# Four layers on one core: GpSimd sums two tiles per add in the attention, TensorE's order is dealt anew, and two products of layer 2 move to GpSimd

## The chip, the cores and the metric

The kernel runs on one core of a Trainium2 chip. The metric is the device time of one launch in microseconds (us); the kernel before took 6111.14 us (median of three runs, 6108.68 to 6115.98). The engines are named as the profile names them: PE is TensorE (its weight loads are PEld), DVE is VectorE, ACT is ScalarE, POOL is GpSimd, SP issues most DMAs.

## The reference, cut to what matters

The input x is 4 x 128 x 64 x 64 (batch, channel, height, width) in float32. Four layers follow each other; the change touches the first (layer 0) and the third (layer 2).

```python
# layer 0: group norm, then attention over the 4096 positions of an image, 4 heads of 32 channels
xn = group_norm(x, gn_w, gn_b)
q, k, v = split(einsum('oc,bchw->bohw', qkv_w, xn) + qkv_b)        # (b, head, 32, 4096) each
attn = softmax(einsum('bhcd,bhce->bhde', q, k) * C ** -0.5)        # 4096 x 4096 per head
out = einsum('bhde,bhce->bhcd', attn, v)
x = einsum('oc,bchw->bohw', proj_w, out) + proj_b[None, :, None, None] + xn
# layer 1: a 3x3 convolution of signs, batch norm, a leaky activation
# layer 2: per window of 64 positions a selective scan, d_in = 256, 16 states
def step(h, (d_t, B_t, C_t, x_t)):
    h = exp(d_t[:, :, None] * A) * h + (d_t * x_t)[:, :, None] * B_t[:, None, :]
    return h, einsum('nds,ns->nd', h, C_t)
y = (ys + xc * D) * silu(z)
x = y @ W_out + b_out + x
# layer 3: linear attention and a small MLP
```

## The kernel before

All of x stays in SBUF as 128 channels x 16384 positions. The layers run one after the other, each with a program of its own for every engine, in an order that is written out by hand; semaphores alone hold the engines together.

**Attention.** For each image (4) and head (4) the 4096 queries are taken in 8 chunks of 512: 128 chunks in all. In a chunk, PE makes 32 score tiles of 128 keys x 512 queries (`tile_scores`, L569), in float16 splits, into three PSUM banks. ACT turns each into probabilities (L509), in float32, in a ring `probs` of 16 tiles. The tiles go three ways at once: PE multiplies them with the values in eleven "slots" (`slot`, L582 and L583). Slots 0 to 9 take three tiles each: the three 32-wide value products go to three column groups of the array, and in the fourth a column of ones sums the third tile of the slot, so that two tiles of three still need summing for the softmax's denominator. That sum is POOL's: `SUMMED` holds the 22 tiles concerned, and POOL adds them one by one, 128x512 each, into `prob_sums` (L371): 21 adds in a chain, each waiting for the one before. Slot 10, the last, takes tiles 30 and 31 and, in the column of ones, POOL's finished sum; so it waits for POOL's last add (`sum_done`, L577). When it is through, ACT copies the four sums out of PSUM (`copy_sums`, L491), PE adds them up (`finish`, L589), ACT makes the reciprocal (L495, L497), and DVE scales (L426).

Beside this, PE makes for the next chunk the scores once more, 32 matmuls into a ring of four banks (L549, the "max" entries), and DVE reduces each to its maximum (L399). After the 32nd, DVE forms the negated row maximum in two float16 columns (L414, L416, L418), PE transposes them (L564), and DVE copies them beside the queries (L420); the next chunk's first scores wait for that copy (`m_ready`). Chunks of heads 0 to 2, and of head 3 where another image follows, also prepare the next head's queries and keys (`prep`, L558, then `split_high` on ACT and `split_low` on DVE). Chunks of head 3 also project (L592).

A few tables set where all this stands: within a chunk `e` counts score tiles 0 to 31. `slot_at` names the slots that PE issues after tile e, `slot_late` those of the chunk before that it issues at tile e of the next chunk (-1: ahead of tile 0), `peaks` the number of max entries after each tile, and `COPY`, `RECIP`, `HI`, `FIN`, `NUM`, `PROJ`, `ADD`, `PREP`, `LO` the tile after which each of the other steps stands on its engine. ACT, ahead of every fourth tile, waits until slots and sums have read the places in the ring that it fills next (`slot_of`, `last_of`).

**Layer 2** (`mamba`) runs over 32 chunks of 512 positions. A chunk has 16 units: eight pairs of states (`SG` = 2 states at a time) times two halves of the 256 inner channels. In unit v, DVE multiplies the B row with delta x into PSUM (`l_h_in`, L1151, 128x1024) and scans over it (`l_state`, L1158); ACT has made the decays (L1090); POOL multiplies the states with the C row (`l_state_c`, L1193), and PE adds the result up in PSUM (L974). States, decays and POOL's products each have a ring of four buffers. After the scan of unit 1, DVE gates the result of the chunk before (`gate`, L1139), which waits for PE's additions of all its 16 units. POOL also does four elementwise steps for the next chunk's delta, at units 8, 10, 11 and 12 (L1176, L1179, L1183, L1186); ACT copies the last of them, delta times x, into PSUM (L1078) at unit 15 for the next chunk's products. SP fetches the B and C rows, eight loads of 1 MB a chunk. PE projects out with a one-row matmul for the bias (L978), and ACT writes the result back (L1082).

## Time and profile before

| what | us |
|---|---|
| timed runs, median of 3 | 6111.14 |
| the profiled execution's own time | 6114.66 |
| its span, first to last instruction | 6112.8 |
| attention, first to last add of POOL | about 115 to 3848 |
| layer 2 | about 4020 to 5903 |
| PE / DVE / POOL / ACT busy in the span | 5535.4 / 5191.9 / 4962.7 / 4386.8 |
| TensorE clock granted, mean | 0.969 |

How to read it: the span holds two long stages, in which different engines are short of time, so the busy shares of the whole span say little, and each stage is looked at by itself. In both stages the same chunk repeats, so a time per chunk times the number of chunks is the time of the stage. A row that sums up a line gives the number of instructions, the time in which any of them ran, the mean of one, and the idle time of the engine just ahead of them with what ended it. Spans of matmuls overlap; their starts tell more than their lengths.

### The profile page before, as it was taken

The page shows a single profiled execution, that of the slowest core. Times are in us where ns is not written, and L with a number is a line of the kernel's source. Part 1 is how long each engine was busy: PE and PEld are TensorE (multiplying, and loading weights), DVE is VectorE, ACT ScalarE, POOL GpSimd, SP SyncE. Part 2 cuts the span into 40 slices and gives each one's busy share as a digit, 9 for nine tenths or more (in the row PEclk, how much of TensorE's full clock was granted, in tenths as well). Part 3 has the DMA queues.
Part 4 walks back from the last instruction along what each step waited for, and adds up shares of the span by engine and source line. Part 5 has one row for each costly group of instructions (what it writes and reads, how often), then busy time and mean ns, then how long its engine had stood idle before and what let it go on. Part 6 is the DMA issues. An engine that isn't in the chain of part 4 may idle for free. (4 is left out here: it accounts for less than half of the span.)

```text
span 6112.8 us, 97915 instructions
## 1 busy us (share of the span) xinstructions
PE 5535.4 (91%) x25004; PEld 1894.2 (31%) x25004; DVE 5191.9 (85%) x6554; ACT 4386.8 (72%) x6914; POOL 4962.7 (81%) x3376
## 2 busy tenths in 40 slices
PE   5999999999999999999999999678888888888868
PEld 2222232222232222232222222233333333333335
DVE  7888887888888888888788887479999999999986
ACT  3888877888877788878788877566666666666633
POOL 2999988999988999989899999167878778787751
PEclk8999999999999999999999999789999999999999
DMA  1000000000000000000000000034444444444421
GB/s 67 0 1 1 0 1 1 1 1 0 1 1 0 1 1 0 1 1 0 1 1 0 1 1 0 4 122 143 143 145 145 142 143 144 145 145 142 142 73 56
DMA packets 80501, 293.39 MB, mean 48 GB/s; under 512 B 6725, under 2 KB 8560, under 8 KB 79728
## 3 DMA queue, kind: packets, MB, share of 16 engines
q1 hardware_dynamic: 78988, 289.68, 13.9%
q8 instruction: 115, 1.88, 0.1%
q14 instruction: 146, 1.20, 0.1%
q10 hardware_dynamic: 1252, 0.64, 0.0%
HBM read 279.81 MB, written 10.49 MB: 47 GB/s over the span
## 5 line engine op out<-in xcount | busy, mean ns | idle before, releaser
L371 POOL TENSOR_TENSOR prob_sums<-prob_sums,probs 128x512 f32<-128x512 f32 x2560 | 3261.2, 1274 | 276.0 <-ACT probs L509 79.3
L399 DVE TENSOR_REDUCE block_max<-ring 128x1 f32<-128x512 f32 x4096 | 2571.7, 685 | 463.9 <-PE ring L549 446.4
L509 ACT ACTIVATE probs<-scores,qk_scale 128x512 f32<-128x512 f32 x4096 | 2522.9, 687 | 604.0 <-PE scores L569 593.7
L1193 POOL TENSOR_TENSOR l_state_c<-l_state,l_bc_rows 128x1024 f32<-128x1024 f32 x512 | 1204.6, 2362 | 381.8 <-DVE l_state L1158 381.8
L582 PE MATMUL out_acc<-probs,v_tiles 128*32 128x512 f32 x8192 | 1418.2, 602 | 76.1 <-POOL prob_sums L371 74.6
L569 PE MATMUL scores<-q_stack,k_stack 98*128 (+1 forms) x4096 | 1422.4, 383 | 39.5 <-DVE q_stack L420 21.3
L549 PE MATMUL ring<-k_stack,q_stack 96*128 96x512 f16 x4096 | 1407.1, 384 | 7.4 <-DVE k_stack L410 7.2
L583 PE MATMUL out_acc<-probs,ones_sq 128*1 128x512 f32 x2560 | 1242.9, 591 | 0.0
L1158 DVE TENSOR_TENSOR_SCAN l_state<-l_decay,l_h_in 128x1024 f32<-128x1024 f32 x512 | 1170.2, 2285 | 16.7
L974 PE MATMUL l_y_acc<-l_state_c,l_ident 128*128 128x512 f32 x2048 | 1007.4, 629 | 172.3 <-POOL l_state_c L1193 172.3
L1090 ACT ACTIVATE l_decay<-l_delta,l_A 128x504 f32<-128x504 f32 x1024 | 668.3, 706 | 345.7 <-DVE l_state L1158 193.5
L569 PEld LDWEIGHTS scores<-q_stack,k_stack 98*128 98x128 f16 x4096 | 377.5, 98 | 1047.9 <-ACT probs L509 614.2
L1151 DVE TENSOR_TENSOR l_h_in<-l_bc_rows,l_delta_x 128x1024 f32<-128x1024 f32 x512 | 628.4, 1227 | 28.8 <-ACT l_delta_x L1078 10.0
L549 PEld LDWEIGHTS ring<-k_stack,q_stack 96*128 (+1 forms) x4096 | 389.7, 98 | 777.3 <-issue 402.8
L974 PEld LDWEIGHTS l_y_acc<-l_state_c,l_ident 128*128 128x128 f32 x2048 | 388.9, 198 | 762.8 <-issue 397.4
L582 PEld LDWEIGHTS out_acc<-probs,v_tiles 128*32 128x32 f32 x8192 | 248.7, 108 | 445.2 <-issue 172.2
L933 PE MATMUL l_front<-l_x_norm,conv_wt 128*128 128x512 f32 x512 | 236.7, 605 | 5.5 <-DVE l_x_norm L1134 5.2
L371 POOL TENSOR_TENSOR prob_sums<-probs 128x512 f32<-128x512 f32 x128 | 163.2, 1275 | 93.8 <-ACT probs L509 93.8
L583 PEld LDWEIGHTS out_acc<-probs,ones_sq 128*1 128x1 f32 x2560 | 145.6, 82 | 230.8 <-issue 230.8
L1176 POOL TENSOR_TENSOR l_log_rest<-l_log_rest,l_exp_abs 128x1024 f32<-128x1024 f32 x32 | 75.6, 2363 | 159.0 <-ACT l_log_rest L1067 159.0
L420 DVE CAST q_stack<-ring 2x512 f32 (+1 forms) x128 | 89.2, 697 | 123.5 <-PE ring L564 123.5
L486 ACT ACTIVATE k_stack<-ring,qk_b 32x512 f32 (+1 forms) x256 | 174.2, 680 | 3.3
(222 smaller groups left out, 3945.3 us busy)
## 6 DMA issues: line engine op xcount, KB each, us to landing
l_bc_rows<-l_bc_dram SPq DMA_DIRECT2D x256, 1024.0 KB, 5.3
x_all<-in_x SPq DMA_DIRECT2D x4, 2048.0 KB, 15.2
out<-out_tile SPq DMA_DIRECT2D x32, 256.0 KB, 2.0
l_bc_dram<-l_bc_rank SPq DMA_DIRECT2D x32, 64.0 KB, 4.9
conv_wt<-in_l_wt SPq DMA_DIRECT2D x1, 576.0 KB, 22.7
conv_wr<-in_l_wr SPq DMA_DIRECT2D x1, 576.0 KB, 4.2
qk_w<-in_qk_w ACTq DMA_DIRECT2D x1, 256.0 KB
l_w_in<-in_l_w_in SPq DMA_DIRECT2D x1, 256.0 KB
```

The lines of the kernel that those rows point to most:

```text
L371: nc.gpsimd.tensor_tensor(PA[:, q, :], src(0) if i == 0 else PA[:, q, :], src(e), ALU.add).then_inc(sum_done, 1)
L399: nc.vector.reduce_max(M8[:, n % DT, n // DT:n // DT + 1], bank, AX.X).then_inc(free, 1)
L509: nc.scalar.activation(P[:, j % NP, e % 2, :], S[:, e % SBANKS, :], ACT.Exp, scale=t.qk_scale[:, 1:2]).then_inc(exp_done, 1)
L549: m = nc.tensor.matmul(bank, QS[nh % 2][0:96, bass.ds(nc_ * CH + (n % DT) * 128, 128)], KS[nh % 2][0:96, (n // DT) * CH:(n // DT + 1) * CH ...
L569: m = nc.tensor.matmul(S[:, e % SBANKS, :], KS[h % 2][0:98, e * 128:(e + 1) * 128], QS[h % 2][0:98, cols(c)], start=True, stop=True)
L582: nc.tensor.matmul(O[HD * g:HD * g + HD, :], VS[:, h, e + g, :], prob(e + g), start=first, stop=(k == SLOTS - 1 - g // 2))
L583: nc.tensor.matmul(O[96:97, :], t.ones[:, 0:1], PA[:, q, :] if final else prob(e + 2), start=first, stop=final).then_inc(pv_done, 1)
L974: m = nc.tensor.matmul(PY[:, v % DH, :], ident[:], HC[:, v % RING, k, :], start=False, stop=(v // DH == GR - 1 and k == SG - 1))
L1090: e = nc.scalar.activation(by_token(DA[:, v % RING, k, :])[:, :, 1:], by_token(DEL[:, q, v % DH, :])[:, :, 1:], ACT.Exp, scale=Am[:, n:n + 1])
L1151: nc.vector.tensor_tensor(HB[:], rows, DTX[:, h, :].unsqueeze(1).to_broadcast([128, SG, CH]), ALU.mult).then_inc(hb_done, 1)
L1158: nc.vector.tensor_tensor_scan(flat(HS[:, v % RING]), flat(DA[:, v % RING]), flat(HB[:]), 0.0, ALU.mult, ALU.add).then_inc(scanned, 1)
L1193: nc.gpsimd.tensor_tensor(HC[:, v % RING], HS[:, v % RING], rows, ALU.mult).then_inc(hc_done, 1)
```

## The change

Attention: `prob_sums` becomes two tiles wide. POOL's first instruction adds tiles 0, 1 to tiles 3, 4, both at once (128x1024); then tiles 6, 7, and so on: eight such adds, two single ones for tiles 15 and 16 (which do not lie side by side in the ring), one that folds the two halves, and two single adds for tiles 30 and 31. That makes 13 instructions in place of 21. Each still waits for the one before. The tables that place the other engines' steps are changed: slots 0 to 7 now stand in four groups and slot 8 ahead of the next chunk's tile 0, slots 9 and 10 together after its tile 5; the max entries, and the places of the copy, the reciprocal, the preparation, the finish and the projection, are dealt anew.

Layer 2: the products of units 5 and 9 are made by POOL (after its own work of units 2 and 6) into a buffer of their own in SBUF, from the same rows and from delta x as it lies in SBUF; DVE scans these two units from that buffer. ACT waits for both before it overwrites delta x. The bias of the output is added by ACT as it writes back, and the one-row matmul goes.

```diff
-SUMMED = [e for e in range(ET) if e % 3 != 2 or e >= 3 * (SLOTS - 1)]
-ADDS = len(SUMMED) - 1
+PAIRED = [e for e in range(3, 3 * (SLOTS - 1), 3) if e % (2 * NP) != 2 * NP - 1]
+SINGLE = [e + k for e in range(3, 3 * (SLOTS - 1), 3) if e not in PAIRED for k in range(2)]
+EARLY = sorted([(e, 2) for e in PAIRED] + [(e, 1) for e in SINGLE])
+FINAL = list(range(3 * (SLOTS - 1), ET))
+ADDS = len(EARLY) + 1 + len(FINAL)
...
-        slot_at = {9: (0, 1), 16: (2,), 18: (3, 4), 22: (5,), 25: (6,), 29: (7, 8)}
-        slot_late = {-1: (9,), 4: (10,)}
...
-        COPY, RECIP, HI = 4, 6, 15
-        FIN, NUM, PROJ, ADD, PREP, LO = 7, 8, 10, 12, 13, 18
+        slot_at = {8: (0, 1), 16: (2, 3), 20: (4,), 24: (5,), 28: (6, 7)}
+        slot_late = {-1: (8,), 5: (9, 10)}
+        peaks = (2, 0, 1, 1, 2, 0, 2, 2, 2, 1, 1, 2, 0, 1, 1, 1, 0, 1, 3, 1, 0, 1, 0, 3, 0, 1, 3, 0, 0, 0, 0, 0)
+        COPY, RECIP, HI = 5, 13, 2
+        FIN, NUM, PROJ, ADD, PREP, LO = 12, 15, 17, 19, 3, 5
...
+                    tiles = lambda e, k: P[:].rearrange("p n k c -> p (n k) c")[:, e % (2 * NP):e % (2 * NP) + k, :]
+                    pool.wait_ge(pv_done, pv.value())
+                    for i, (e, k) in enumerate(EARLY):
+                        pool.wait_ge(exp_done, ex.value(e + k))
+                        if i > 0:
+                            pool.wait_ge(sum_done, sm.value(i))
+                        half = slice(0, 2) if k == 2 else slice((e - 3) % 3, (e - 3) % 3 + 1)
+                        nc.gpsimd.tensor_tensor(PA[:, q, half, :], tiles(0, 2) if i == 0 else PA[:, q, half, :], tiles(e, k), ALU.add).then_inc(sum_done, 1)
+                    pool.wait_ge(sum_done, sm.value(len(EARLY)))
+                    nc.gpsimd.tensor_tensor(PA[:, q, 0, :], PA[:, q, 0, :], PA[:, q, 1, :], ALU.add).then_inc(sum_done, 1)
+                    for i, e in enumerate(FINAL):
                         pool.wait_ge(exp_done, ex.value(e + 1))
...
+AHEAD = {2: 5, 6: 9}
...
-                nc.tensor.matmul(PF[:, 0, :], out_b[:], ones_row[:], start=True, stop=False)
...
-                nc.scalar.copy(windows(X[:, cols(n)]), by_window(PF[:, 0, :])).then_inc(added, 1)
+                nc.scalar.activation(windows(X[:, cols(n)]), by_window(PF[:, 0, :]), ACT.Identity, bias=out_b[:, 0:1]).then_inc(added, 1)
...
+                    fed = HX if v in AHEAD.values() else HB
+                    if fed is HB:
+                        dve.wait_ge(scanned, scn.value())
+                        rows = ROWS_BC[:, g % RING, 0].rearrange("p (k t) -> p k t", k=SG)
+                        nc.vector.tensor_tensor(HB[:], rows, DTX[:, h, :].unsqueeze(1).to_broadcast([128, SG, CH]), ALU.mult).then_inc(hb_done, 1)
...
-                    nc.vector.tensor_tensor_scan(flat(HS[:, v % RING]), flat(DA[:, v % RING]), flat(HB[:]), 0.0, ALU.mult, ALU.add).then_inc(scanned, 1)
+                    nc.vector.tensor_tensor_scan(flat(HS[:, v % RING]), flat(DA[:, v % RING]), flat(fed[:]), 0.0, ALU.mult, ALU.add).then_inc(scanned, 1)
...
+            def product_ahead(u):
+                g, h = u // DH, u % DH
+                pool.wait_ge(bc_loaded[g % RING], bcl[g % RING].value(16 * (g // RING + 1)))
+                pool.wait_ge(dx_done, dxd.value())
+                rows = ROWS_BC[:, g % RING, 0].rearrange("p (k t) -> p k t", k=SG)
+                nc.gpsimd.tensor_tensor(HX[:], rows, REST[:, h, :].unsqueeze(1).to_broadcast([128, SG, CH]), ALU.mult).then_inc(ahead_done, 1)
```

What that does to the order is seen at three places. First, PE at the start of a chunk (`scores` are the score tiles, `ring` the max entries, `out_acc` a slot). Before, from the third score tile on, up to the last slot, the one that reads `prob_sums`, and what follows it:

```order
189 L568 ISA
190 L569 MATMUL scores<-q_stack,k_stack 128x512
191 L539 ISA
192 L549 MATMUL ring<-k_stack,q_stack 128x512
193 L568 ISA
194 L569 MATMUL scores<-q_stack,k_stack 128x512
195 L539 ISA
196 L549 MATMUL ring<-k_stack,q_stack 128x512
197 L577 ISA
198 L582 MATMUL out_acc<-probs,v_tiles 32x512 x2
199 L583 MATMUL out_acc<-prob_sums,ones_sq 1x512
200 L568 ISA
```

and now, from tile 5 on:

```order
199 L579 MATMUL scores<-q_stack,k_stack 128x512
200 L589 ISA
201 L592 MATMUL out_acc<-probs,v_tiles 32x512 x3
202 L593 MATMUL out_acc<-probs,ones_sq 1x512
203 L587 ISA
204 L592 MATMUL out_acc<-probs,v_tiles 32x512 x2
205 L593 MATMUL out_acc<-prob_sums,ones_sq 1x512
206 L578 ISA
207 L579 MATMUL scores<-q_stack,k_stack 128x512
```

The last slot has moved from tile 4 to tile 5 and has slot 9 directly ahead of it. Second, DVE in units 4 to 6 of layer 2's first chunk, where a product (`l_h_in`) and a scan (`l_state`) took turns; now:

```order
2232 L1167 TENSOR_TENSOR l_h_in<-l_bc_rows,l_delta_x 128x1024
2233 L1177 SCALAR_TENSOR_TENSOR l_state<-l_decay,l_h_in 128x1024
2234 L1177 SCALAR_TENSOR_TENSOR l_state<-l_decay,l_h_in_ahead 128x1024
2235 L1167 TENSOR_TENSOR l_h_in<-l_bc_rows,l_delta_x 128x1024
2236 L1177 SCALAR_TENSOR_TENSOR l_state<-l_decay,l_h_in 128x1024
```

Unit 5's scan follows unit 4's directly and reads the new buffer. Third, POOL in the same chunk, which before had no `l_h_in_ahead`:

```order
1005 L1221 TENSOR_TENSOR l_state_c<-l_state,l_bc_rows 128x1024 x3
1006 L1213 TENSOR_TENSOR l_h_in_ahead<-l_bc_rows,l_log_rest 128x1024
1007 L1221 TENSOR_TENSOR l_state_c<-l_state,l_bc_rows 128x1024 x4
1008 L1213 TENSOR_TENSOR l_h_in_ahead<-l_bc_rows,l_log_rest 128x1024
1009 L1221 TENSOR_TENSOR l_state_c<-l_state,l_bc_rows 128x1024 x2
1010 L1196 TENSOR_TENSOR l_log_rest<-l_log_rest,l_exp_abs 128x1024
1011 L1221 TENSOR_TENSOR l_state_c<-l_state,l_bc_rows 128x1024 x2
```

The two new products stand behind the state products of units 2 and 6, ahead of POOL's work for the next chunk's delta.

## Rows read from the trace of the kernel before

**Rows 1.** Busy us of each engine in a chunk of head 1, of head 3, and layer 2

```profile
core 0: us, PE busy (x) PEld busy (x) DVE busy (x) ACT busy (x) POOL busy (x), PEclk, DMA share, GB/s
2021.13:2049.55 28.42, 27.70 (x159) 8.22 (x158) 23.96 (x41) 23.93 (x40) 26.68 (x23) 1.00 0.01 2
865.15:894.42 29.27, 28.59 (x161) 8.68 (x160) 25.21 (x41) 23.28 (x39) 26.65 (x22) 1.00 0.00 1
4020.00:5900.00 1880.00, 1622.91 (x3392) 628.39 (x3392) 1843.33 (x1084) 1228.12 (x1823) 1485.92 (x636) 0.95 0.42 142
```

**Rows 2.** Groups by line: xcount | busy us, mean ns | idle before us <-releasers

```profile
L371 POOL TENSOR_TENSOR prob_sums<-prob_sums,probs 128x512 f32<-128x512 f32 x2560 | 3261.2, 1274 | 276.0 <-ACT probs L509 79.3 <-POOL prob_sums L371 0.9
L509 ACT ACTIVATE probs<-scores,qk_scale 128x512 f32<-128x512 f32 x4096 | 2522.9, 687 | 604.0 <-PE scores L569 593.7 <-POOL prob_sums L371 3.7
L1193 POOL TENSOR_TENSOR l_state_c<-l_state,l_bc_rows 128x1024 f32<-128x1024 f32 x512 | 1204.6, 2362 | 381.8 <-DVE l_state L1158 381.8
L1158 DVE TENSOR_TENSOR_SCAN l_state<-l_decay,l_h_in 128x1024 f32<-128x1024 f32 x512 | 1170.2, 2285 | 16.7
L1151 DVE TENSOR_TENSOR l_h_in<-l_bc_rows,l_delta_x 128x1024 f32<-128x1024 f32 x512 | 628.4, 1227 | 28.8 <-ACT l_delta_x L1078 10.0
```

**Rows 3.** POOL in order of time, that chunk of head 1: start, us, xcount [idle before]

```profile
2021.13 1.27 POOL L371 TENSOR_TENSOR prob_sums<-probs 128x512 f32<-128x512 f32 x1
2026.70 22.89 POOL L371 TENSOR_TENSOR prob_sums<-prob_sums,probs 128x512 f32<-128x512 f32 x17 [0.25 <-ACT probs L509]
2049.55 1.28 POOL L371 TENSOR_TENSOR prob_sums<-probs 128x512 f32<-128x512 f32 x1
```

**Rows 4.** ACT in order of time, the start of that chunk

```profile
2022.37 0.59 ACT L491 COPY out_sums<-out_acc 97x512 f32<-97x512 f32 x1 [0.26 <-PE out_acc L583]
2024.54 0.59 ACT L495 ACTIVATE recip_rows<-ring 32x512 f32<-32x512 f32 x1 [0.41 <-PE ring L589]
2025.81 1.84 ACT L509 ACTIVATE probs<-scores,qk_scale 128x512 f32<-128x512 f32 x3
```

**Rows 5.** PE in order of time, in and just behind the chunks of head 1

```profile
2005.15 0.38 PE L569 MATMUL scores<-q_stack,k_stack 98*128 98x512 f16 x1
...
2007.31 0.39 PE L569 MATMUL scores<-q_stack,k_stack 98*128 98x512 f16 x1
...
2008.83 0.38 PE L569 MATMUL scores<-q_stack,k_stack 98*128 98x512 f16 x1
2009.05 0.38 PE L549 MATMUL ring<-k_stack,q_stack 96*128 96x512 f16 x1
2009.36 0.63 PE L582 MATMUL out_acc<-probs,v_tiles 128*32 128x512 f32 x3
...
2010.35 0.39 PE L569 MATMUL scores<-q_stack,k_stack 98*128 98x512 f16 x1
...
2049.64 0.62 PE L582 MATMUL out_acc<-probs,v_tiles 128*32 128x512 f32 x2 [0.55 <-POOL prob_sums L371]
```

**Rows 6.** Single lines: xcount: duration ns min/median/max, first and last start, form

```profile
L371 POOL TENSOR_TENSOR prob_sums<-prob_sums,probs x2560: 1261/1270/3194, 117.6 to 3846.7; 128x512 f32<-128x512 f32 x197
L418 DVE SCALAR_TENSOR_TENSOR max_cols<-row_max,max_cols x128: 165/167/1216, 111.5 to 3813.1; 128x4 f16<-128x4 f32 x128
L452 DVE COPY xn_batch<-x_all x3: 2873/2890/2892, 793.8 to 2670.4; 128x4096 f32 x3
L1139 DVE TENSOR_TENSOR l_y_gated<-l_y_acc,l_z_silu x32: 1198/1198/1224, 4082.7 to 5903.2; 128x1024 f32<-128x1024 f32 x32
```

**Rows 7.** Layer 2 in order of time, the end of one chunk: POOL, PE, DVE

```profile
5012.47 6.98 POOL L1193 TENSOR_TENSOR l_state_c<-l_state,l_bc_rows 128x1024 f32<-128x1024 f32 x3
5019.50 1.98 PE L974 MATMUL l_y_acc<-l_state_c,l_ident 128*128 128x512 f32 x4 [0.32 <-POOL l_state_c L1193]
5021.08 2.29 DVE L1158 TENSOR_TENSOR_SCAN l_state<-l_decay,l_h_in 128x1024 f32<-128x1024 f32 x1
5023.28 1.20 DVE L1139 TENSOR_TENSOR l_y_gated<-l_y_acc,l_z_silu 128x1024 f32<-128x1024 f32 x1
```

More of the change, by code:

```diff
@@ L284, in attention @@
         rows = lambda h: slice(HD * h, HD * h + HD)
[L285 removed]
+        taken_by = [(e, i + 1) for i, (e, _) in enumerate(EARLY)] + [(e, len(EARLY) + 2 + i) for i, e in enumerate(FINAL)]
+        last_of = lambda p: max([1] + [i for e, i in taken_by if e // 2 <= p])
         slot_of = lambda p: (2 * p + 1) // 3
[L287 to L291 removed]
+        slot_at = {8: (0, 1), 16: (2, 3), 20: (4,), 24: (5,), 28: (6, 7)}
[3 more added lines that the diff above has]
+        FIN, NUM, PROJ, ADD, PREP, LO = 12, 15, 17, 19, 3, 5
         def ring(h, c, more):
@@ L582, in slot @@
                     nc.tensor.matmul(O[HD * g:HD * g + HD, :], VS[:, h, e + g, :], prob(e + g), start=first, stop=(k == SLOTS - 1 - g // 2))
-                nc.tensor.matmul(O[96:97, :], t.ones[:, 0:1], PA[:, q, :] if final else prob(e + 2), start=first, stop=final).then_inc(pv_done, 1)
+                nc.tensor.matmul(O[96:97, :], t.ones[:, 0:1], PA[:, q, 0, :] if final else prob(e + 2), start=first, stop=final).then_inc(pv_done, 1)
             def finish(lay, e, h, c):
@@ L977, in project_out @@
             def project_out(n):
-                nc.tensor.matmul(PF[:, 0, :], out_b[:], ones_row[:], start=True, stop=False)
-                nc.tensor.matmul(PF[:, 0, :], ident[:], windows(X[:, cols(n)]).rearrange("p h n w -> p n h w"), start=False, stop=False)
+                nc.tensor.matmul(PF[:, 0, :], ident[:], windows(X[:, cols(n)]).rearrange("p h n w -> p n h w"), start=True, stop=False)
                 for h in range(DH):
@@ L1065, in front @@
                 if v == 10:
+                    if busy:
+                        ahd.n += len(AHEAD)
+                        act.wait_ge(ahead_done, ahd.value())
                     act.wait_ge(plus_done, pls.next())
@@ L1164, in _ @@
             normalise()
-            chunks(dve, chunk, [(rsd, 1), (dtx, 1), (hbd, UNITS), (da, UNITS), (scn, UNITS), (hcf, UNITS),
+            chunks(dve, chunk, [(rsd, 1), (dtx, 1), (hbd, UNITS - len(AHEAD)), (ahd, len(AHEAD)), (da, UNITS), (scn, UNITS), (hcf, UNITS),
                                 (accd, UNITS)] + [(t, 16 * GR // RING) for t in bcl])
@@ L1170, in _ @@
         def _(pool):
-            scn, accf, lsd, lnd, rst, dld = Tally(RING), Tally(), Tally(), Tally(), Tally(), Tally()
+            scn, accf, lsd, lnd, rst, dld, dxd = Tally(RING), Tally(), Tally(), Tally(), Tally(), Tally(), Tally()
+            bcl = [Tally() for _ in range(RING)]
             def softplus(v, q):
@@ L1193, in chunk @@
                     nc.gpsimd.tensor_tensor(HC[:, v % RING], HS[:, v % RING], rows, ALU.mult).then_inc(hc_done, 1)
+                    if v in AHEAD:
+                        product_ahead(AHEAD[v])
                     if more:
                         softplus(v, 1 - q)
+                for t in bcl:
+                    t.n += 16 * GR // RING
             for v in range(UNITS):
                 softplus(v, 0)
-            chunks(pool, chunk, [(scn, UNITS), (accf, UNITS), (lsd, 1), (lnd, 1), (rst, 2), (dld, 1)])
-ZEROED = 6 + RING
+            chunks(pool, chunk, [(scn, UNITS), (accf, UNITS), (lsd, 1), (lnd, 1), (rst, 2), (dld, 1), (dxd, 1)] + [(t, 16 * GR // RING) for t in bcl])
+ZEROED = 5 + RING
 H3 = 8
```

41 lines of the change are left out of this document (18 added, 23 removed).

## The prediction, made before the changed kernel had run

> **What bounds the kernel now.** I read the busy times by stage first, then the groups by line, then one chunk of each stage in order of time, and last the shortest and longest runs of single lines. A chunk of heads 0 to 2 takes 28.42 us, with POOL busy 26.68 and PE 27.70 [rows 1]; PE's figure is inflated, since its matmuls overlap. POOL's 21 adds of 1.27 us start 1.35 us apart (17 of them take 22.89 us [rows 3]), so 21 of them need 28.2: POOL hardly rests. What closes the circle is a loop. POOL's last add ends at 2049.59 (2026.70 + 22.89); PE's last slot starts at 2049.64 and had waited for it [rows 3, 5]. In the chunk of rows 4, ACT copies the sums once that slot is through (2022.37), makes two exponentials, the reciprocal (2024.54), and from 2025.81 the exponential that POOL's fifth add needs; POOL starts it at 2026.70, the only add with an idle time ahead [rows 3, 4]. From there 17 adds follow. One turn is 28.42, of which 22.89 is POOL and some 5.5 PE and ACT. In chunks of head 3, PE has the projection too, and the chunk takes 29.27 with POOL no busier [rows 1]: there PE sets the time.
>
> In layer 2 a chunk takes 58.73 us (31 gates from 4082.7 to 5903.2 [rows 6]) and DVE is busy 1843 of 1880 us; POOL is busy 1486 [rows 1]. DVE's scans have 16.7 us of idle time ahead of all 512 [rows 2]. DVE sets the time, and POOL has about 12 us a chunk free.
>
> **Attention, part by part.** POOL loses eight instructions a chunk. No row has an add of 128x1024. It costs at least a single add, 1.27, and hardly more than two, 2.55; I take the 2.36 us of layer 2's products, of the same size on the same engine [rows 2]. With the 0.08 between chained adds (1.35 less 1.27), eight doubles take 2.44 each and five singles 1.35: 26.2 in place of 28.2. That alone would bring 2 us a chunk, but the loop decides, not POOL's sum, and the order is new.
>
> I lay the new loop from the spacings in rows 5. Narrow matmuls start 0.22 apart (2008.83, 2009.05); the change to a slot takes 0.31 (2009.05, 2009.36); a slot then lasts until 2010.35, 0.99 later; a pair of slots separates its neighbours by 2.16 (2005.15, 2007.31). From the start of the last slot to score tile 6: 0.99. Then tile 6, two max entries, tile 7, two max entries, tile 8, one max entry: seven steps of 0.22 = 1.5. The pair of slots 0 and 1: 2.16. Tile 9, max entry, tile 10: 0.65. Tile 10 starts 5.3 us after the last slot. Its exponential follows 0.42 later (the score's 0.38 and a handover), another 0.15 later because ACT has just begun tile 9's, takes 0.69 [rows 2], and POOL starts 0.2 after its end, as in 2026.70 against 2026.50 [rows 3, 4]: 1.5 in all. That tile is what POOL's third add (tiles 9, 10) waits for, and it comes after POOL has done the first two. From there six doubles (14.6), four singles (5.4) and the last (1.27): 21.3. With 0.05 back to PE the turn is 28.15. Two more ways round, by tile 13 and by tile 15 behind the reciprocal that now stands after tile 13, come to 27.9 to 28.1 by the same steps. So the loop gives up 0.27 us of 28.42, not 2: POOL's part falls from 22.9 to 21.3, but the part through PE and ACT grows from 5.5 to 6.8. With doubles at 2.55 the turn would be 29.3, dearer than before; at 1.27 PE would decide. Heads 0 to 2 have 96 chunks, of which some 90 are like this: 24 us.
>
> PE's own work in a chunk: 64 narrow matmuls 14.0, four pairs of slots 7.8, two single ones 2.2, the preparation 0.9, the finish 1.1, row maxima and slot 8 1.3, and 0.3 of waiting for the row maxima: 27.5. It is below the loop, so the one group of slots less costs or saves nothing there. In head 3 it decides: 27.5 + 0.9 for the projection = 28.4, I take 28.5, since POOL's waits are close: 0.77 us on 28 chunks, 21 us. At the end of each image the new order leaves three slots and the fold over with nothing beside them, where two slots and a single add were left: one slot (0.86) and one add (1.35) later, four times: -9 us. Attention: 24 + 21 - 9 = 36 us less.
>
> ACT's copy, the reciprocal and the splits are moved, not changed; ACT is busy 23.9 of 28.4 and covers them. The split stands after tile 2 now, and ACT there waits for PE's preparation behind tile 3, some 0.5 us; tile 6, which needs tile 3's exponential, comes 0.05 later at most.
>
> **DVE and POOL hold each other up.** L418, four elements wide with both inputs in SBUF, takes 0.17 us, and 1.2 at the longest: just a POOL add [rows 6]. One of POOL's adds takes 3.19 in place of 1.27, where DVE copies a whole image for 2.89 [rows 6]. So whichever comes first makes the other wait. In the attention a double add holds L418 for up to 2.36 in place of 1.27. By the spacings above, the last three max entries start 17.5 us after the last slot; three reductions and the row maximum later, at 20.1, DVE comes to L416 and L418, while POOL is in its add of tiles 24, 25 (19.3 to 21.6): the row maxima come 0.7 late. The next tile 0 is then at 23.5, the last slot could start 4.4 later, at 27.9, and POOL still ends at 28.1. The wait is covered by 0.25.
>
> The Trainium skill, page "SBUF — State Buffer", section "Who interferes with whom", has it as a rule: a DVE instruction with two SBUF inputs contends with a GpSimd instruction that reads SBUF, and the one that issues first keeps the other out for its whole length. The trace agrees where it can show it (L418: 1.2 us against 0.17). The rule speaks against the second part of this change, whose scans read both inputs from SBUF: by it each of them would stop POOL for a whole scan, and layer 2 would gain as in the next paragraph rather than 75 us.
>
> **Layer 2.** DVE loses two products of 1.23 us: 2.45 a chunk. POOL gets two of 2.36. The two scans now read decays and products from SBUF, both, while POOL reads SBUF all the time; before, the products lay in PSUM. No row has so long an instruction of that kind beside POOL. Bounds: nothing, or the whole 2.29 of the scan for POOL and up to 2.36 for DVE. I take the whole, by L418 and the 3.19. From the end of scan 2 (0): POOL does product 2 (to 2.4), the product for unit 5 (4.8) and product 3 (7.1). Scan 4 ends at 7.2, scan 5 starts at once and POOL's product 4 waits until 9.5. Products 4, 5, 6, the one for unit 9, and 7 run to 21.2. Scan 9 could start at 20.3, waits 0.95, and runs to 23.5; POOL waits for it. Product 8 ends at 25.9, and eleven more at 2.33 apart (a third of 6.98 [rows 7]) end at 51.4. PE adds the last one up in 2.0, and the gate can start at 53.5. Before, POOL's last product ended at 5019.45 (5012.47 + 6.98), PE was through at 5021.5 and the gate started at 5023.28, held by DVE's own scan (5021.08 + 2.29) [rows 7]: POOL had 1.8 us to spare. From scan 2 to the next gate it was 58.73 less 4.7 (gate, product, scan) = 54.0 or 54.1. So the gate comes 0.6 earlier, set now by POOL and not by DVE, whose own saving would be 2.45 - 0.95. 0.6 on 31 chunks: 18 us.
>
> POOL's step for delta (unit 12) ends at 44.5 on this line, ACT's copy of it at 45.5, and DVE wants it at 45.7. The loads of rows wait for POOL's products, which are at most 5 us later, and reach DVE several units ahead of use. The bias matmul on PE and the changed write-back on ACT (0.6 either way) cost nothing: ACT is busy 1228 of 1880 us [rows 1].
>
> **Sum.** 36 + 18 = 54 us. The profiled execution took 6114.7; less 54 that is 6060.7. The median of the runs lies 3.5 lower, 0.06%. I say 6058.
>
> **Rivals.** (1) POOL and the scans from SBUF don't hinder each other. For it: no row shows such a scan. Against: L418. Then DVE saves 2.4 a chunk, 75 us in place of 18: 6000. (2) PE's own work becomes the bound in the attention, because handovers in my loop are shorter than I take them (it has eight of about 0.1 to 0.2). Against: the same steps give 28.4 for the loop before. 27.5 on 90 chunks saves 83 in place of 24: 6000. (3) Slower: the row maxima fall behind the next double add. L416 and L418 then come after 21.7 instead of at 20.1, or L418 loses its race with the add that starts 0.08 after the last. POOL is busy until 24.1, the next tile 0 is at 25.8, and the last slot cannot start before 30.2: 1.8 us a chunk above the time before. It decides from 1.6 us of delay on DVE's way there, or from that race. Maximum of L418 shows that such a meeting happens now. In half of the 96 chunks: +86, and without their 12 of gain 6155. (4) It does little: the loop is 0.3 longer than laid, so that heads 0 to 2 gain nothing, and in layer 2 POOL gets in first at unit 4, so that scan 5 waits 2.4: the chunk is 0.8 longer than before, +25. With head 3 and the ends, 6113.
>
> **How the numbers follow.** Forecast 0.45 (alone 6025 to 6095: 0.25 us a chunk either way, and half of layer 2's 18), (1) 0.15, (2) 0.12, (3) 0.13, (4) 0.15. A measurement tells 0.2%, 12 us, from no change: faster means under 6099, slower over 6123. Faster: 0.44 from the forecast, 0.27 from (1) and (2), 0.02 from (4): 0.73. Slower: 0.12 from (3), 0.03 from (4): 0.15. The rest, 0.12, is the same. The range 5975 to 6130 leaves out most of (3) and the edge of (1) with (2).
>
> **What would show it.** First adds of POOL 28.15 us apart in heads 0 to 2 and 28.5 in head 3; doubles of 2.36; POOL idle for about 0.9 ahead of its third add and for longer ahead of its first; L418 held in most chunks, without the last slot waiting for more than POOL. In layer 2, gates 58.1 apart; scans from the new buffer of 2.3 at unit 5 and 3.2 at unit 9, if the waiting is counted in them, and a POOL product of 4.6 beside unit 5. The forecast is wrong if doubles take 2.5 or more, if POOL's products beside those scans stay at 2.36, or if chunks of heads 0 to 2 fall out of step with POOL.

## The result, and the profile after

After takes 6089.23 us (median of 6 runs, 6085.84 to 6089.56), before 6112.72 beside it (6 runs, 6108.68 to 6115.98): ratio 0.9961, interval 0.9948 to 0.9974. So it is faster, by 23.5 us where 54 were forecast, and the two halves came out the other way round. From the first exponential to the last write-back of the attention, before takes 3743.8 us and after 3767.9: 24.0 more, where 36 less were forecast. From there to the end of layer 2's last gate it is 2046.8 and 1998.4: 48.3 less, forecast 18.

What the attention did shows when its chunks are sorted (from the first exponential of a chunk to that of the next; sums in us). The last two columns are two kernels of the experiments, told below.

| chunks | before | after | maxima in PSUM | and split later at image starts |
|---|---|---|---|---|
| first of an image, 4 | 113.0 | 125.2 (+12.3) | 124.7 | 114.9 |
| heads 0 to 2, images 0 to 2, inner 66 | 1871.4 | 1881.8 (+10.4) | 1860.1 (-11.3) | 1860.7 |
| heads 0 to 2, image 3, 23 | 660.5 | 653.4 (-7.1) | 649.8 (-10.7) | 650.0 |
| last of head 2, images 0 to 2, 3 | 93.5 | 94.3 (+0.8) | 95.4 | 95.9 |
| first of head 3, images 0 to 2, 3 | 108.8 | 111.7 (+3.0) | 111.9 | 114.8 |
| head 3, images 0 to 2, inner 18 | 526.0 | 528.2 (+2.2) | 528.1 | 528.3 |
| head 3, image 3, 7 | 203.4 | 201.1 (-2.2) | 201.6 | 203.3 |
| last of an image, 4 | 167.2 | 171.9 (+4.7) | 170.1 | 169.9 |
| attention | 3743.8 | 3767.9 (+24.0) | 3741.7 (-2.1) | 3737.8 (-6.0) |

Between kernels with the same attention the first and the fifth row scatter: two kernels with the old one (told below) give 110 in the first and 110 and 115 in the fifth, one with the new gives 128 and 112, so a difference of 3 us in these rows says little. In image 3 the six chunks at the starts of heads that took 29.05 to 31.05 in before take 28.32 to 28.71 in after, 7.6 us less together and so the whole gain of that row; what made them long was not tested.

Busy times in after of a chunk of head 2, a chunk of head 3 and layer 2, to be read against [rows 1]:

```profile
core 0: us, PE busy (x) PEld busy (x) DVE busy (x) ACT busy (x) POOL busy (x), PEclk, DMA share, GB/s
2275.10:2303.70 28.60, 27.67 (x162) 8.42 (x158) 24.14 (x39) 23.21 (x39) 25.28 (x14) 1.00 0.01 1
2829.50:2858.80 29.30, 28.76 (x161) 8.93 (x160) 24.25 (x41) 23.65 (x39) 25.23 (x13) 1.00 0.00 0
4042.00:5880.00 1838.00, 1565.73 (x3334) 599.75 (x3334) 1779.24 (x1021) 1226.96 (x1825) 1747.01 (x700) 0.98 0.42 145
```

In the attention POOL now rests 3 us a chunk, and the chunk is longer all the same. In layer 2 POOL is busy 1747 of 1838 us (before 1486 of 1880).

Single lines (xcount: duration ns min/median/max, first and last start, form): first L416 of before, then lines of after, where L426 and L428 are the old L416 and L418 [rows 6]:

```profile
L416 DVE TENSOR_SCALAR max_cols<-row_max x128: 172/218/1133, 111.3 to 3812.9; 128x4 f16<-128x4 f32 x128
...
L375 POOL TENSOR_TENSOR prob_sums<-probs x128: 2346/2360/2372, 121.9 to 3844.6; 128x1024 f32<-128x1024 f32 x128
L426 DVE TENSOR_SCALAR max_cols<-row_max x128: 173/1127/2072, 111.3 to 3837.7; 128x4 f16<-128x4 f32 x128
L428 DVE SCALAR_TENSOR_TENSOR max_cols<-row_max,max_cols x128: 165/166/167, 111.5 to 3838.2; 128x4 f16<-128x4 f32 x128
L1177 DVE TENSOR_TENSOR_SCAN l_state<-l_decay,l_h_in_ahead x64: 2265/2490/2769, 4058.7 to 5850.0; 128x1024 f32<-128x1024 f32 x64
L1221 POOL TENSOR_TENSOR l_state_c<-l_state,l_bc_rows x512: 2335/2359/4372, 4044.4 to 5874.5; 128x1024 f32<-128x1024 f32 x171
```

A double add takes the 2.36 us that were forecast. L426, four elements wide, takes 1.13 us in the median where it took 0.22 before: it is held, which means that it has been issued but stands until POOL's add is through. L428 never is.

One turn of a chunk in heads 0 to 2, in order of time, of POOL, DVE, PE and ACT (start, us, engine, line, operation, xcount [idle before]):

```profile
2282.37 17.27 POOL L375 TENSOR_TENSOR prob_sums<-prob_sums,probs 128x1024 f32<-128x1024 f32 x8 [0.68 <-ACT probs L519]
...
2301.06 2.61 POOL L381 TENSOR_TENSOR prob_sums<-prob_sums,probs 128x512 f32<-128x512 f32 x2
...
2295.85 0.19 DVE L424 TENSOR_REDUCE row_max<-block_max 128x4 f32<-128x32 f32 x1
2296.07 1.14 DVE L426 TENSOR_SCALAR max_cols<-row_max 128x4 f16<-128x4 f32 x1
2297.24 0.17 DVE L428 SCALAR_TENSOR_TENSOR max_cols<-row_max,max_cols 128x4 f16<-128x4 f32 x1
2298.14 0.70 DVE L430 CAST q_stack<-ring 2x512 f32 x1 [0.72 <-PE ring L574]
...
2299.19 0.38 PE L579 MATMUL scores<-q_stack,k_stack 98*128 x1 [0.37 <-DVE q_stack L430]
...
2305.03 0.39 PE L579 MATMUL scores<-q_stack,k_stack 98*128 x1 [0.25 <-ACT probs L519]
...
2302.20 0.68 ACT L496 ACTIVATE q_stack<-ring,qk_b 64x512 f32 x1 [0.58 <-PE ring L568]
2302.89 1.37 ACT L496 ACTIVATE k_stack<-ring,qk_b 32x512 f32 x2
2304.29 1.84 ACT L519 ACTIVATE probs<-scores,qk_scale 128x512 f32<-128x512 f32 x3
```

The chain in it: POOL's third add starts at 2282.37. The add of tiles 24 and 25 ends at 2297.18, 14.8 later, and until then L426, issued at 2296.07, is held. Score tile 0 starts at 2299.19, 2.0 after that end. ACT makes three exponentials, waits 0.58 for the preparation, splits, and exponential 3 ends 5.8 after tile 0's start, at 2304.98. Tile 6 has waited for it (0.25), and POOL's next third add starts 5.97 after tile 6, at 2311.00. 14.8 + 2.0 + 5.8 + 0.05 + 5.97 = 28.6: the chunk. POOL's last add had ended at 2303.67, so the last slot no longer decides.

Layer 2 of after, a chunk in order of time: POOL, DVE, and its end on PE and DVE:

```profile
5029.08 2.36 POOL L1213 TENSOR_TENSOR l_h_in_ahead<-l_bc_rows,l_log_rest 128x1024 f32<-128x1024 f32 x1
5031.40 11.34 POOL L1221 TENSOR_TENSOR l_state_c<-l_state,l_bc_rows 128x1024 f32<-128x1024 f32 x4
5042.69 2.37 POOL L1213 TENSOR_TENSOR l_h_in_ahead<-l_bc_rows,l_log_rest 128x1024 f32<-128x1024 f32 x1
5045.01 6.65 POOL L1221 TENSOR_TENSOR l_state_c<-l_state,l_bc_rows 128x1024 f32<-128x1024 f32 x2
...
5033.69 2.27 DVE L1177 TENSOR_TENSOR_SCAN l_state<-l_decay,l_h_in_ahead 128x1024 f32<-128x1024 f32 x1
...
5046.78 2.73 DVE L1177 TENSOR_TENSOR_SCAN l_state<-l_decay,l_h_in_ahead 128x1024 f32<-128x1024 f32 x1
...
5077.17 1.98 PE L986 MATMUL l_y_acc<-l_state_c,l_ident 128*128 128x512 f32 x4 [0.33 <-POOL l_state_c L1221]
5079.19 1.22 DVE L1153 TENSOR_TENSOR l_y_gated<-l_y_acc,l_z_silu 128x1024 f32<-128x1024 f32 x1 [0.54 <-PE l_y_acc L986]
```

Four of POOL's products take 11.34 and two 6.65, where they would take 9.3 and 4.7 at 2.31 apart: each scan from the new buffer costs POOL about 2.0. The gate waits 0.54 for PE, which had waited for POOL, where before the gate followed DVE's own scan [rows 7]: POOL sets the chunk, as forecast. In the steady part gates are 57.34 us apart, before 58.79.

### The profile page after: what moved, and what is told of

It reads as the page before. It is cut to its first block and busy times, and to the rows that moved or that the text cites. A ratio compares the mean times of both kernels' runs of the same rounds, so it can differ in the third digit from the quotient of the medians.

```text
span 6087.6 us, 95242 instructions
## 1 busy us (share of the span) xinstructions
PE 5496.4 (90%) x24940; PEld 1886.8 (31%) x24940; DVE 5167.6 (85%) x6489; ACT 4396.9 (72%) x6914; POOL 5040.2 (83%) x2416
## 5 line engine op out<-in xcount | busy, mean ns | idle before, releaser
L375 POOL TENSOR_TENSOR prob_sums<-prob_sums,probs 128x1024 f32<-128x1024 f32 (+1 forms) x1152 | 2442.1, 2120 | 210.2 <-ACT probs L519 131.6
L579 PE MATMUL scores<-q_stack,k_stack 98*128 (+1 forms) x4096 | 1463.4, 383 | 55.0 <-ACT probs L519 25.0
L592 PE MATMUL out_acc<-probs,v_tiles 128*32 128x512 f32 x8192 | 1408.0, 603 | 35.7 <-POOL prob_sums L381 29.8
L1221 POOL TENSOR_TENSOR l_state_c<-l_state,l_bc_rows 128x1024 f32<-128x1024 f32 x512 | 1320.1, 2601 | 90.1 <-DVE l_state L1177 88.7
L559 PE MATMUL ring<-k_stack,q_stack 96*128 96x512 f16 x4096 | 1348.0, 384 | 14.2 <-DVE k_stack L420 6.4
L1177 DVE TENSOR_TENSOR_SCAN l_state<-l_decay,l_h_in 128x1024 f32<-128x1024 f32 x448 | 1023.9, 2285 | 25.4 <-ACT l_decay L1104 8.0
L375 POOL TENSOR_TENSOR prob_sums<-probs 128x1024 f32<-128x1024 f32 x128 | 302.1, 2360 | 334.9 <-ACT probs L519 332.6
L1167 DVE TENSOR_TENSOR l_h_in<-l_bc_rows,l_delta_x 128x1024 f32<-128x1024 f32 x448 | 550.1, 1228 | 26.5 <-ACT l_delta_x L1092 10.0
L381 POOL TENSOR_TENSOR prob_sums<-prob_sums,probs 128x512 f32<-128x512 f32 x256 | 324.9, 1269 | 21.1
```

The lines of the kernel that those rows point to most:

```text
L375: nc.gpsimd.tensor_tensor(PA[:, q, half, :], tiles(0, 2) if i == 0 else PA[:, q, half, :], tiles(e, k), ALU.add).then_inc(sum_done, 1)
L559: m = nc.tensor.matmul(bank, QS[nh % 2][0:96, bass.ds(nc_ * CH + (n % DT) * 128, 128)], KS[nh % 2][0:96, (n // DT) * CH:(n // DT + 1) * CH ...
L579: m = nc.tensor.matmul(S[:, e % SBANKS, :], KS[h % 2][0:98, e * 128:(e + 1) * 128], QS[h % 2][0:98, cols(c)], start=True, stop=True)
L592: nc.tensor.matmul(O[HD * g:HD * g + HD, :], VS[:, h, e + g, :], prob(e + g), start=first, stop=(k == SLOTS - 1 - g // 2))
L1167: nc.vector.tensor_tensor(HB[:], rows, DTX[:, h, :].unsqueeze(1).to_broadcast([128, SG, CH]), ALU.mult).then_inc(hb_done, 1)
L1177: nc.vector.tensor_tensor_scan(flat(HS[:, v % RING]), flat(DA[:, v % RING]), flat(fed[:]), 0.0, ALU.mult, ALU.add).then_inc(scanned, 1)
```

## Experiments

Each kernel is compared with before on the same chip; before took 6115.1 to 6115.5 us there.

**Half and half.** Two kernels with one half of the change each.

> Attention of the kernel before, layer 2 of the kernel after (its bias and its two products made ahead). Theory: the two halves of the change do not touch each other, and the trace gives attention +24.0 us and layer 2 -47.7 us, so this kernel should take 6112.7 - 47.7 = 6065 us (6060 to 6070), faster than both, with layer 2's gates 57.3 us apart and attention's chunks 28.4. Rival, the split of the recorded prediction (attention faster, layer 2 only -18): 6095. Second rival: attention leaves something behind that layer 2 profits from (its clock, its start), then something between, near 6085.

Measured: 6065.94 us, ratio 0.9918 (0.9903 to 0.9933); gates 57.34 apart, attention 3746.1.

> Attention of the kernel after, layer 2 of the kernel before, except for the bias, which the smaller buffer needs. Theory: +24 us, 6112.7 + 24 = 6137 us (6130 to 6143), chunks of heads 0 to 2 at 28.6 us, image ends 44 us. Rival, the recorded prediction: -36, 6077 us. The bias alone is to be worth nothing: layer 2's gates stay 58.8 us apart; if they come below 58.5 the bias is part of what layer 2 gained.

Measured: 6137.81 us, ratio 1.0035 (1.0022 to 1.0048); attention 3770.8, gates 58.79 as in before. The halves add up, the attention is what was lost, and the bias is worth nothing.

**The split moved.** The wait of 0.58 in front of the split stands in the chain above, so I moved it.

```diff
-        COPY, RECIP, HI = 5, 13, 2
-        FIN, NUM, PROJ, ADD, PREP, LO = 12, 15, 17, 19, 3, 5
+        COPY, RECIP, HI = 5, 13, 4
+        FIN, NUM, PROJ, ADD, PREP, LO = 12, 15, 17, 19, 3, 7
```

> After, with ScalarE's split of q and k behind exponential 4 in place of 2 (and VectorE's half of it at step 7 in place of 5). Theory A (the split, which waits for its preparation, stands in the loop in front of exponential 3, for which score tile 6 waits): tile 6 starts 0.5 us after the last slot instead of 0.84, and a chunk of heads 0 to 2 goes from 28.64 to 28.3 us. 66 such chunks in images 0 to 2: -21 us, 6068. Rival B (GpSimd's hold on the row maxima alone sets the chunk, the split has slack): 28.64 stays, 6089. Rival C (the split only moves to a place where it costs the same, in front of exponential 5): 28.6, 6087.

Measured: 6135.79 us, ratio 1.0036 (1.0022 to 1.005); 28.98 us in the mean of the 66 chunks (after 28.51). None of the three: tile 6 did come 0.53 after the last slot's last matmul had started (0.84 in after), but POOL's adds then wait further on. POOL in hi4, and PE's weight loads for the max entries (group by line, 150 to 3800 us) in hi4 and, below it, in after:

```profile
2304.53 2.34 POOL L375 TENSOR_TENSOR prob_sums<-prob_sums,probs 128x1024 f32<-128x1024 f32 x1 [1.33 <-ACT probs L519]
2307.21 2.37 POOL L375 TENSOR_TENSOR prob_sums<-prob_sums,probs 128x1024 f32<-128x1024 f32 x1 [0.34 <-ACT probs L519]
2309.78 12.39 POOL L375 TENSOR_TENSOR prob_sums<-prob_sums,probs 128x512 f32<-128x512 f32 x6 [0.20 <-ACT probs L519]
...
L559 PEld LDWEIGHTS ring<-k_stack,q_stack 96*128 (+1 forms) x3925 | 381.8, 97 | 693.2 <-DVE block_max L409 248.3 <-issue 180.7 <-DVE x_all L440 1.0
...
L559 PEld LDWEIGHTS ring<-k_stack,q_stack 96*128 (+1 forms) x3983 | 387.9, 97 | 581.4 <-issue 189.7 <-DVE block_max L409 85.3 <-DVE k_stack L420 20.5
```

The preparation keeps one of the ring's four banks until DVE's half is through, now two steps longer, and PE waits 248 us for DVE's reductions in place of 85. Score tiles 10, 13 and 15 come late, and with them POOL's third, fourth and fifth add.

With the same edit, and tile 9 taken out of `PAIRED`:

> As the run with the split behind exponential 4, and tiles 9 and 10 added one by one (1.27 + 1.27 us) in place of both at once (2.36): GpSimd's third add then waits for exponential 9, which ends 0.57 us before exponential 10. Theory A with GpSimd's chain as the loop that is left: each chunk gets shorter by about 0.78 - 0.32 more than in the run before, 27.9 us; 66 chunks by -0.74 and 30 of image 3 by -0.4: -61, 6028 us. Rival B (the hold on the row maxima sets the chunk): 28.64 and 6089. Rival D: the chunk stops at PE's own work, 28.2 or more, 6060.

Measured: 6139.67 us, ratio 1.0037 (1.0023 to 1.005). Nothing gained: the adds behind wait for later tiles. And with ACT's split at 4, but `LO` left at 5:

> After, with ScalarE's split behind exponential 4, but VectorE's half of it left at step 5. With the split at 4 and VectorE's half at 7 tile 6 did start 0.53 us after the last slot, as theory A had it, but the chunk took 28.95: VectorE was without a pause from step 6 to the finish, and TensorE waited for it three times before tile 13. Theory A2 (VectorE's half in the wrong place was the new bound): at step 5 it falls into VectorE's pause of 1.77 us, and the chunk comes to 28.3 us, 6067. Rival (ScalarE's three split operations of 2.1 us delay the exponentials as much behind 4 as in front of 3): 28.9, 6130.

Measured: 6169.68 us, ratio 1.0088 (1.0073 to 1.0104), 29.18 a chunk. A2 falls, and the chunk is longer than its rival said too: DVE now stands in front of its half until ACT is through, and every max entry behind it with it. DVE in one chunk, and PE's weight loads again:

```profile
2322.21 0.74 DVE L419 SCALAR_TENSOR_TENSOR q_stack<-ring,qk_b,q_stack 32x512 f32 x1 [1.42 <-ACT k_stack L496]
...
L559 PEld LDWEIGHTS ring<-k_stack,q_stack 96*128 (+1 forms) x3895 | 380.0, 98 | 705.6 <-issue 187.4 <-DVE k_stack L420 130.0 <-DVE block_max L409 98.6
```

So the split's place was not free to move. These three runs cannot tell what the chunk would be without the hold.

**The hold taken away.** First with L426 and L428 left out:

> After, without the two small VectorE operations that turn the row maxima into two half-precision columns (the columns stay zero, so the scores are not lowered by their maximum); VectorE's reduction and TensorE's matmuls for them stay. Theory A (GpSimd's double add of tiles 24 and 25 holds the first of the two for 1.14 us, and so the next chunk's tile 0, ScalarE's split, exponential 3 and tile 6): tile 0 comes some 1.3 us earlier, the split no longer stands in the loop, what is left is GpSimd's own loop through the last slot, 28.3 to 28.4 us a chunk in place of 28.64: -18 us, 6071. Rival B (the hold is covered, the split's wait alone makes the loop): 28.6, 6087. Rival C (TensorE's own work sets the chunk): 28.6.

Measured: 6061.4 us, ratio 0.9911 (0.9896 to 0.9926), 28.19 a chunk. Theory A stands, and the attention loses 27 us where 18 were expected. Then with nothing left out; only the place of the row maxima changes:

```diff
-                nc.vector.reduce_max(M4[:], M8[:], AX.X).then_inc(m_step, 1)
+                M4 = A[:, lay.at["rows"][1], 0:DT]
+                nc.vector.reduce_max(M4, M8[:], AX.X).then_inc(m_step, 1)
```

> After, with the row maxima that the two small VectorE operations read kept in PSUM (in the bank that the transposed rows get next) in place of SBUF; nothing is left out. Without those operations a chunk took 28.18 us. Theory (GpSimd keeps VectorE out only where VectorE's inputs are read from SBUF; the first of the two now reads PSUM alone, the second one of two): they take 0.2 us each, the row maxima come 1.0 us earlier, the last slot and GpSimd alone set the turn: 28.2 us, image totals as without the two operations plus 0.3 us here and there: 6063 us, below both kernels. Rival (the hold does not depend on where the input lies, or the second operation, which still reads the half-precision column from SBUF, is held instead): 28.6, 6089. Rival in between (the second is held in some chunks): 28.4, 6075.

Measured: 6062.77 us, ratio 0.9914 (0.9901 to 0.9928), 28.18 a chunk. The two lines and POOL's third add of one chunk in this kernel:

```profile
L427 DVE TENSOR_SCALAR max_cols<-ring x128: 164/165/168, 111.0 to 3811.4; 128x4 f16<-128x4 f32 x128
L429 DVE SCALAR_TENSOR_TENSOR max_cols<-ring,max_cols x128: 164/165/166, 111.2 to 3811.6; 128x4 f16<-128x4 f32 x128
...
2290.72 17.25 POOL L375 TENSOR_TENSOR prob_sums<-prob_sums,probs 128x1024 f32<-128x1024 f32 x8 [0.59 <-ACT probs L520]
```

Not one of 128 is held. POOL's last add had ended at 2283.88: the third add comes 6.84 later, and the loop through the last slot is back. Moving 2 KB from SBUF to PSUM is worth 26 us of attention. With tiles 9 and 10 single on top:

> As the run with the row maxima in PSUM, and tiles 9 and 10 added one by one. The turn is then GpSimd's end, last slot, tile 6, tile 9 and not tile 10: in the kernel without the two operations exponential 9 ended 6.06 us after GpSimd's last add and GpSimd's second add 6.23, and the third started at 6.84. Theory (GpSimd's loop is all that sets the chunk): the third add starts at 6.31, 0.53 earlier, and the two singles are 0.19 dearer than the double: 27.84 us in place of 28.18, 96 chunks by 0.34: 33 us less, 6030. Rival (TensorE's own work, by my count 27.5, is really 28 or more): 28.1, 6058. Rival (another hold or wait takes its place, as it did where the split was moved): 28.2 or more, 6063 or more.

Measured: 6062.03 us, ratio 0.9911 (0.9896 to 0.9926), 28.17 a chunk. POOL in one chunk of it:

```profile
2285.91 5.05 POOL L375 TENSOR_TENSOR prob_sums<-prob_sums,probs 128x1024 f32<-128x1024 f32 x3
2291.13 2.38 POOL L375 TENSOR_TENSOR prob_sums<-prob_sums,probs 128x1024 f32<-128x1024 f32 x1 [0.17 <-POOL prob_sums L375]
2293.69 12.38 POOL L375 TENSOR_TENSOR prob_sums<-prob_sums,probs 128x512 f32<-128x512 f32 x6 [0.19 <-POOL prob_sums L375]
```

The wait ahead of tile 9 is gone, but POOL rests 0.17 ahead of tiles 12, 13 and 0.19 ahead of tile 15, whose exponential has ended just before, at 2293.5. My theory falls, the second of its rivals (another wait takes the place) comes nearest: as I read these rows, two ways through ACT are almost equally long.

**Order and adds apart.** The old tables with double adds:

> After, with the tables of the kernel before (slots, maxima, copy, reciprocal, split and finish at their old steps), so only the double adds, with layer 2 as in after. Theory: GpSimd's third add now waits for exponential 10, which in the old order ends 7.7 us after GpSimd's last add; 21.3 us of adds follow; 29.0 to 29.1 us a chunk in heads 0 to 2 instead of 28.64: 96 chunks by 0.4, some +40: 6130. The new order is what the double adds need, it is not the cause of the loss. Rival (the new order is the cause; the double adds save GpSimd 2 us and so the chunk falls below 28.4): 28.0, 6040.

Measured: 6257.03 us, ratio 1.0221 (1.0206 to 1.0237). Its four runs lie from 6240.76 to 6277.69, far wider apart than those of any other kernel here; in the profiled one, the longest, the 66 chunks take 29.1 to 32.8. The direction was right, the size was not. DVE in one chunk:

```profile
2426.30 0.19 DVE L424 TENSOR_REDUCE row_max<-block_max 128x4 f32<-128x32 f32 x1
2426.52 0.17 DVE L426 TENSOR_SCALAR max_cols<-row_max 128x4 f16<-128x4 f32 x1
2426.73 2.34 DVE L428 SCALAR_TENSOR_TENSOR max_cols<-row_max,max_cols 128x4 f16<-128x4 f32 x1
2429.79 0.70 DVE L430 CAST q_stack<-ring 2x512 f32 x1 [0.72 <-PE ring L574]
```

L426 slips through between two adds, L428 loses the race and waits for a whole double add (median of all 128: 2.34). And POOL's second add already waits, for exponential 7. What each of the two costs was not taken apart. The new tables with single adds (and layer 2 of after):

> The new tables of order with the single adds of the kernel before, and layer 2 of after. Theory: no add waits for its tile in this order, so GpSimd is busy without a pause, 21 adds of 1.35 us: 28.33 us a chunk in heads 0 to 2, or up to 0.3 more where the row maxima meet an add; attention as in the kernel before or some 10 us less at the heads' ends: 6055 to 6066. Then the double adds shorten nothing that the order does not, and what they added is their longer hold. Rival (the order itself costs the 24 us): 28.64, 6090. Rival (without the double adds the order is worth 0.3 us more than with them, since TensorE is free to run ahead): 28.0, 6040.

Measured: 6078.91 us, ratio 0.9941 (0.9926 to 0.9956). A chunk takes 28.25, near the theory's 28.33; L416 is held for 0.84 in the median, and the 66 chunks give 7.0 less than before. The total misses it: starts (+9.9), ends (+4.1) and head 3 (+6.9) belong to the new order. With double adds the same 66 chunks take 10.4 more than before, without the hold 11.3 less. So against single adds in the same order the double adds cost 0.26 us a chunk as they are (10.8 us over the whole attention). With nothing held they are 0.07 shorter than single adds whose L416 is still held; single adds without that hold were not run, so what the double adds save by themselves stays open.

**Layer 2 with one product.** `AHEAD = {2: 5}`, attention of before:

> Attention of the kernel before, layer 2 of the kernel after, but one product made ahead (for unit 5) and not two. With two the gates were 57.34 us apart, with none 58.79, and with two GpSimd was the one without idle time, while VectorE had 0.54 us ahead of its gate. Theory: the first product takes one multiplication off VectorE (scan 4 to scan 5: 3.58 to 2.21 us, -1.38) and does all the good, so that VectorE sets the gate again, at 57.41; the second only passes the bound to GpSimd (its product of 2.31 and some 1.9 of a blocked product). So 57.4, and 6066 us plus 2: 6068. Rival (each product brings half of it): 58.06, 6088. Rival (a product costs GpSimd and VectorE more than it saves unless there are two): 58.8, 6112.

Measured: 6081.63 us, ratio 0.9943 (0.993 to 0.9957), gates 57.79 apart: 1.00 less than before, the second product brings another 0.45. The theory's bound is right, its size is not. Groups by line and the end of a chunk, DVE:

```profile
L1167 DVE TENSOR_TENSOR_SCAN l_state<-l_decay,l_h_in 128x1024 f32<-128x1024 f32 x478 | 1092.5, 2286 | 26.4 <-ACT l_decay L1094 10.7 <-DVE l_h_in L1157 2.7
...
5114.56 2.29 DVE L1167 TENSOR_TENSOR_SCAN l_state<-l_decay,l_h_in 128x1024 f32<-128x1024 f32 x1 [0.19 <-ACT l_decay L1094]
5118.30 2.29 DVE L1167 TENSOR_TENSOR_SCAN l_state<-l_decay,l_h_in 128x1024 f32<-128x1024 f32 x1 [0.19 <-ACT l_decay L1094]
5120.51 1.20 DVE L1143 TENSOR_TENSOR l_y_gated<-l_y_acc,l_z_silu 128x1024 f32<-128x1024 f32 x1
```

The gate follows DVE's scan at once, so DVE bounds it. But three scans of this chunk wait 0.19 for ACT's decays, 0.16 more than the usual 0.035: 1.38 - 0.47 = 0.91, and the chunk shown, from gate to gate 57.86, is 0.93 shorter than before's.

**The start of an image.** Maxima in PSUM, and the split behind exponential 4 in the first chunk of an image only:

> As the run with the row maxima in PSUM; in the first chunk of each image alone, ScalarE's split stands behind exponential 4 and VectorE's half at step 7. The four first chunks took 113 us in the kernel before, 125 in after and in the run with the maxima in PSUM, 116 where the split stood behind exponential 4 in all chunks. Theory (in that chunk ScalarE stands 1.7 to 2.2 us in front of the split, because TensorE comes to the preparation late and at its low clock, and tile 6 waits for exponential 3 behind it): the four first chunks come back to 117 or less, -8 us, 6055. Rival (the first chunk is long because of TensorE's clock alone, and in the other run it was short because the image ended otherwise): 124, 6062. Rival (what is saved in the first chunk is given back in the second): the first falls and the second grows, 6062.

Measured: 6057.7 us, ratio 0.9906 (0.9889 to 0.9922); the four first chunks take 114.9. This is the shortest median of all, but its interval overlaps that of the maxima in PSUM alone, and of the 9.8 us that the first chunks gain the attention as a whole keeps 3.9. ACT at the start of the second image, in after and in this kernel:

```profile
1063.27 1.27 ACT L519 ACTIVATE probs<-scores,qk_scale 128x512 f32<-128x512 f32 x2 [0.59 <-PE scores L579]
1066.68 0.68 ACT L496 ACTIVATE q_stack<-ring,qk_b 64x512 f16<-64x512 f32 x1 [2.15 <-PE ring L568]
1067.38 1.37 ACT L496 ACTIVATE k_stack<-ring,qk_b 32x512 f16<-32x512 f32 x2
```

```profile
1056.98 0.69 ACT L522 ACTIVATE probs<-scores,qk_scale 128x512 f32<-128x512 f32 x1 [1.46 <-PE scores L582]
1057.57 0.67 ACT L499 ACTIVATE q_stack<-ring,qk_b 64x512 f16<-64x512 f32 x1
```

In after ACT stands 2.15 us in front of the split; here it makes exponential 4 first, and the split does not wait.

## Why the prediction was right in parts and wrong

The time lay in the range and "faster" came true, but the mechanism did not: the gain of 36 us forecast for the attention became a loss of 24, and the 18 of layer 2 became 48. That these two errors of opposite sign still add up to "faster" is luck.

**The step that failed first: "the wait is covered by 0.25".** The double add was priced right (2.36), the hold was seen coming and laid almost where it was: row maxima at 20.1 after POOL's last add (measured 20.9 in the chunk above), POOL busy until 21.6 (22.0), tile 0 at 23.5 (24.0). What it meets was wrong, and so was the sign that was named for it: L428, the old L418, is not held in most chunks but never, and the one that is held is L426, ahead of it. The prediction compared tile 0 with the last slot and let the split go with "0.05 later at most". But tile 6 waits for exponential 3, and the split, with its own wait for the preparation, stands between: 5.8 us from tile 0 to the end of exponential 3. Added to tile 0 at 24.0 that is 29.8, 1.3 after POOL's end at 28.5, where the last slot alone would have let tile 6 start 1.0 after that end. So the turn no longer runs through the last slot but through the hold and the split, and the 66 chunks take 28.51 in the mean. With the hold away the loop laid by hand holds: third add 6.84 after POOL's end (forecast 5.3 + 1.5), a chunk of 28.18 (28.15), the way by tile 15 28.17 (27.9 to 28.1), and 22 us less in 89 chunks (24). The last agreement is in part luck: 6.5 of the 22 come from the six long chunks of image 3, and the 66 others gain 0.17 each where 0.27 was forecast. The hold costs 25 us: +3.3 against -22.0 in the second and third row of the table.

Here the Trainium skill, page "SBUF — State Buffer", section "Who interferes with whom", says more than the prediction drew from it: a DVE instruction with at most one SBUF input, outside the modes that use both ports, does not contend with GpSimd, while `tensor_scalar` can enter such a mode and then contends. The trace agrees on these four lines: L426, a `tensor_scalar` from SBUF, is held, the reduction L424 never is (185 to 188 ns), and with the maxima in PSUM neither L427 nor L429, which has one input left in SBUF, is. Which mode the engine was in no run here shows.

**Rival 3** took its mechanism from the same place, and the old order shows it in full: L428 waits for the next double add in most chunks, 2.34 us. In after the race is won every time, since L426 ends with an add and L428 starts 0.03 later, ahead of the next.

**Head 3: "PE sets the time, 28.5".** Forecast -21, measured 0 (+2.2 and -2.2). PE's own work was counted well: from one start to the next in the chunk of head 3 above, its instructions take 29.3 us, of which 1.1 is more than such pairs take elsewhere: tile 6 behind exponential 3 0.34, four narrow matmuls 0.58 (for two of them, max entries, the waits name DVE's reductions), tile 0 behind the row maxima 0.19. That leaves 28.2, forecast 28.4 (the prediction's terms for PE add up to 27.6, not 27.5, and count slots 0 to 7 as the table in the diff places them, in five groups, not the four that the description of the change names). The step forgot that an engine which leads still waits. This is read from the trace; no run took those waits away, and with the hold gone the chunk stayed at 29.34.

**Ends and starts of images.** +9 was forecast for the ends, +4.7 came. Nothing was forecast for the starts, where +12.3 came; the split there is most of it, since moving it in these chunks alone takes 9.8 off them in the last experiment.

**Layer 2: the bound right, the price too high.** POOL sets the gate, as forecast, and DVE and POOL hold each other up. But "I take the whole, by L418" was too much: a scan from SBUF adds 1.9 and 2.0 to POOL's product (4.26 and 4.34 in the chunk above, 4.25 to 4.37 in all 64, against 2.35), not 2.29, and scan 9 waits 0.45 (2.73 against 2.27), not 0.95. On the forecast's own line, from the end of scan 2, product 8 ends at 25.05 and not at 25.9, and the gate starts at 52.6 and not 53.5: those 0.85 us are the difference between the 0.6 forecast and the 1.45 measured, 31 times. The second product, which moves the bound to POOL, still pays 0.45.
